# Moving the weighting of the first eight expert tiles from VectorE to ScalarE

## Chip, cores and metric

The kernel runs on one core of a Trainium2 chip. The metric is the device time of one execution in microseconds (us); lower is better. Engines are named as the profile names them: PE is TensorE's matmul, PEld its weight load, DVE is VectorE, ACT is ScalarE, POOL is GpSimd, SP is SyncE, which issues DMAs.

## What is computed

The network is a deformable convolution block, an attention layer and a mixture of experts on 1024 tokens of 256 channels, all in fp32. The change lies in the last part alone. There each token takes two of eight experts, and the result of an expert is scaled by the token's weight for it and added:

```python
def body(acc, params):
    wg, wv, wo, we = params
    hidden = jax.nn.silu(xf @ wg) * (xf @ wv)
    return (acc + we[:, None] * (hidden @ wo), None)
out, _ = jax.lax.scan(body, jnp.zeros_like(xf), (w_gate, w_value, w_out, combine.T))
```

## The kernel before

Tokens are not multiplied by all eight experts. They are scattered into a table in HBM (`routed`), sorted by expert, and the expert loop works through 23 tiles of 128 rows. The first eight tiles are one of each expert, in a fixed order, and are written out in the program; from tile 8 on the expert of a tile is read from a small table (`tile_e`) by a register load on each engine.

The kernel is written with one program per engine, hand-ordered, and semaphores between them. In the expert loop each engine runs a function `step(s, ...)` for tile s, and part of a step's work is on tile s-1 or s+1. Matmuls use each operand in two parts: a high part, rounded by ScalarE, and a low part, the rest, which VectorE subtracts. What each engine does in step s, in order:

- **PE**: the six gate products of tile s (L960, L964, L968), the transposes of the hidden rows of tile s-1 (L977) and of the input rows of tile s+1 (L938), the six value products of tile s (again L960, L964, L968), then `down(s-1)`: twelve products into a PSUM bank (L987 with the high part of the hidden rows, L990 with their low part, L993 with the low part of the output weights). The last of L993 raises `yo_mm`.
- **ACT**: `silu(s)` (L1276), the high part of the hidden rows of tile s-1 (L1282), the high part of the rows of tile s+1 (L1270), in steps 3 to 6 one high part of the up-weights of a later expert (`up_high`, L1199), then `down_high(s)` (L1264), the high part of the output weights of tile s. `down_high(s)` waits for `yo_mm` of tile s-1, since `down(s-1)` reads the same buffer.
- **DVE**: `hidden_low(s-1)` (L1760), `rows_in(s+1)` (L1748), the product `hidden(s)` (L1756), one low part of the up-weights (`up_low`, L1447), `weighted(s-1)` (L1772), `down_low(s)` (L1743), which waits for `down_high(s)`, and in steps 1, 2, 4, 5 and 6 a second `up_low`. PE's value products of the next step, or its gate products, wait for these `up_low` results as long as the up-weights of an expert are first met; from step 7 on there are none left.
- **POOL**: `add(j)` (L495), an indirect DMA that adds the weighted rows of tile j to the output in HBM. It waits for the weighted rows, and for the add of tile j-1 to have landed. When it is issued it raises `add_turn`, for which the weighting of the next tile waits (its buffer has two slots).

`weighted(j)` reads the PSUM bank of `down(j)`, multiplies each row by the token's weight (one number per partition, which came with the rows in `xg`) and writes `y_moe`. Its semaphore `yo_ev` is waited for by POOL's `add`, by PE's `down` two tiles later (the bank) and by SP's loads of rows (the slot in `xg`).

Of the kernel before, what the change touches and what calls it, by code (L numbers as in the profile page):

```python
# [45 lines left out]
NSLOT = 4  # L46
# [67 lines left out]
def conv_attn_moe_kernel(nc, x, w1t, vec, rows, woff, w2r, w3t, wq, wk, wv, wo, gate_w, w_gate, w_value, w_out,  # L114
                         sel, grid, mats, out):
    ctx = ExitStack()
    with ctx:  # L117
# [160 lines left out]
        s_set fin_mm bias_mm bias_set gn2_st gn2_mm gn2_var gn2_rs gn2_ab relu2 c3_mm gn3_st gn3_mm gn3_var gn3_rs res3 y_cm  # L278
        tr1 t_cp ln1_var ln1_rs ln1_ab xn1 qk_mm vo_mm fold_mm qk_hi vo_hi qk_lo vo_lo fold_set xt1 xt1_ev xt1_lo q_mm v_mm q_ev q_lo v_ev sc_mm nmax exp_a e_tr e_ev ctx_mm
        t2_set ln2_var ln2_rs ln2_ab xn2 xt2 xt2_ev lg_mm lg_set lg_sub lg_exp picked_set rank_mm pos_set row_set slot_set cnt_mm table pad_row_set pads_set  # L280
        t2_st pad_st scat_issued scat_done gx0 gx1 gx2 gx3 xg_mm xg_hi xg_lo up_hi up_lo g_mm u_mm silu h_set ht_mm ht_hi ht_lo wo_hi wo_lo yo_mm yo_ev ids_turn ids_set add_turn added
        dve_chain zeros_set pool_z woff_z""".split()
        S = {n: ctx.enter_context(nc.semaphore(n)) for n in names}

        def wait_buffer(engine, name, n):

            if not isinstance(n, int) or n > 0:
                engine.wait_ge(S[name], n)

# [6 lines left out]
        def landed_at(j):  # L296

            return 16 * (j // NSLOT + 1)
# [45 lines left out]
        @block.sync  # L344
        def _(sp):
            xv = x.rearrange("(k p) t -> p k t", p=P)
            for b in range(B):
                cols = slice(b * HW, (b + 1) * HW)
                sp.dma_start(x_sb[:, :, cols], xv[:, :, cols]).then_inc(S[f"ld_x{b}"], 16)
            sp.dma_start(grid_sb[:], grid).then_inc(S["ld_off"], 16)  # L350

            sp.wait_ge(S["ld_off"], 112)
            for d in range(2):
                sp.dma_start(w3_sb[CB * d:CB * d + CB, :], w3t).then_inc(S["ld_w3"], 16)
            for dst, src in ((wq_sb, wq), (wk_sb, wk), (wv_sb, wv), (wo_sb, wo)):
                sp.dma_start(dst[:], src.rearrange("(k p) m -> p k m", p=P)).then_inc(S["ld_attn"], 16)
            sp.dma_start(rows_sb[:], rows).then_inc(S["ld_attn"], 16)
            sp.dma_start(gate_sb[:], gate_w.rearrange("(k p) m -> p k m", p=P)).then_inc(S["ld_router"], 16)
            def load_expert(dst, src, e, k, done):
                n = dst.shape[1] // NE  # L360
                sp.dma_start(dst[:, e * n:(e + 1) * n].rearrange("p (k f) -> p k f", k=k),
                             src[e].rearrange("(k p) f -> p k f", p=P)).then_inc(S[done], 16)

            for e in range(NE):
                load_expert(wg_all, w_gate, e, CT, "ld_up")
            for e in range(NEARLY):
                load_expert(wv_all, w_value, e, CT, "ld_up")

            sp.wait_ge(S["pads_set"], 2)
            sp.dma_start(routed[EMPTY:EMPTY + P, :], pad_rows[:]).then_inc(S["pad_st"], 16)  # L370

            sp.wait_ge(S["fin_mm"], 2 * K9)
            for e in range(NEARLY):
                load_expert(wo_all, w_out, e, FT, "ld_dn")

            for b in range(B):
                sp.wait_ge(S["t2_set"], TB * (b + 1))
                sp.dma_start(out[b * HW:(b + 1) * HW, :].rearrange("(i p) c -> p i c", p=P),
                             t_tok[:, TB * b:TB * (b + 1), :]).then_inc(S["t2_st"], 16)
            sp.dma_start(out[T:T + P, :], t_tok[:, 0, :]).then_inc(S["t2_st"], 16)  # L380

            sp.wait_ge(S["pad_row_set"], 1)
            for e in range(0, NE, 2):
                row = sp.value_load(pad_row[0:1, e:e + 1], min_val=0, max_val=EMPTY - P)
                sp.dma_start(routed[bass.ds(row, P), :], pad_rows[:]).then_inc(S["pad_st"], 16)

            def load_rows(j, slot_, row):

                wait_buffer(sp, "xg_mm", j - NSLOT + 1)
                wait_buffer(sp, "yo_ev", j - NSLOT + 1)  # L390
                wait_buffer(sp, "ids_set", j - NSLOT + 1)
                sp.dma_start(xg[:, slot_, :], routed[row, :]).then_inc(S[f"gx{slot_}"], 16)

            def load_first(j):
                load_rows(j, j % NSLOT, slice(ORDER[j] * REGION, ORDER[j] * REGION + P))

            def load_more(j, slot_):

                row = sp.value_load(tile_row[0:1, bass.ds(j - NE, 1)], min_val=0, max_val=EMPTY)
                load_rows(j, slot_, bass.ds(row, P))  # L400

            sp.wait_ge(S["pad_st"], 16 * (NE + 1))
            sp.wait_ge(S["scat_done"], 16 * TT * TOPK)
            for j in range(NSLOT):
                load_first(j)

            for e in range(NEARLY, NE):
                load_expert(wv_all, w_value, e, CT, "ld_up2")
            for e in range(NEARLY, NE):
                load_expert(wo_all, w_out, e, FT, "ld_dn2")  # L410
            for j in range(NSLOT, NE):
                load_first(j)
            sp.wait_ge(S["table"], 1)
            for j in range(NE, FIRST + 1):
                load_more(j, j % NSLOT)
            with sp.Fori(0, LOOPS) as i:
                for u in range(NSLOT):
                    load_more(NSLOT * i + FIRST + 1 + u, (FIRST + 1 + u) % NSLOT)
            sp.wait_ge(S["added"], 16 * NTILE)

        @block.gpsimd
        def _(pool):
# [64 lines left out]

            def add(j, slot_):

                pool.wait_ge(S["yo_ev"], j + 1)  # L490
                pool.wait_ge(S["ids_set"], j + 1)
                wait_buffer(pool, "added", 16 * j)

                pool.sem_inc(S["add_turn"], 1)
                pool.indirect_dma_start(out, bass.IndirectOffsetOnAxis(ap=ids[:, slot_:slot_ + 1], axis=0), y_moe[:, slot_, :], None,  # L495
                                        compute_op=ALU.add).then_inc(S["added"], 16)
# [27 lines left out]
        def _(pe):  # L524
# [455 lines left out]
            def down(j, slot_):  # L980
                o = pb[6 + slot_][:, 0:C]

                wait_buffer(pe, "yo_ev", j - 1)
                pe.wait_ge(S["ht_hi"], j + 1)
                pe.wait_ge(S["wo_hi"], j + 1)
                for f in range(FT):
                    pe.matmul(o, hT[:, 0, f, :], wo_r[:, 0, f * C:(f + 1) * C], start=(f == 0), stop=False)  # L987
                pe.wait_ge(S["ht_lo"], j + 1)
                for f in range(FT):
                    pe.matmul(o, hT[:, 1, f, :], wo_r[:, 0, f * C:(f + 1) * C], start=False, stop=False)  # L990
                pe.wait_ge(S["wo_lo"], j + 1)
                for f in range(FT):
                    last = pe.matmul(o, hT[:, 0, f, :], wo_r[:, 1, f * C:(f + 1) * C], start=False, stop=(f == FT - 1))  # L993
                last.then_inc(S["yo_mm"], 1)
# [34 lines left out]
        def _(act):  # L1029
# [226 lines left out]
            def down_high(j):  # L1256

                if isinstance(j, int) and j < NE:
                    e = ORDER[j]
                    act.wait_ge(S["ld_dn" if e < NEARLY else "ld_dn2"], 16 * (NEARLY if e < NEARLY else NE - NEARLY))  # L1260
                else:
                    e = act.value_load(tile_e[0:1, bass.ds(j - NE, 1)], min_val=0, max_val=NE - 1)
                wait_buffer(act, "yo_mm", j)
                act.activation(wo_r[:, 0, :], wo_all[:, bass.ds(e * (FT * C), FT * C)], ACT.Copy).then_inc(S["wo_hi"], 1)  # L1264
# [13 lines left out]
            def hidden_transposed(j):  # L1278
# [2 lines left out]
                act.wait_ge(S["ht_mm"], j + 1)  # L1281
                act.activation(hT[:, 0].rearrange("p f t -> p (f t)"), pb[5][:], ACT.Copy).then_inc(S["ht_hi"], 1)  # L1282

            def step(s, odd, halves=()):
                silu(s, odd)
                hidden_transposed(s - 1)
                rows_in(s + 1, 1 - odd)
                for n in halves:
                    up_high(n)
                down_high(s)  # L1290

            for n in range(4, HIGH_AHEAD):
# [13 lines left out]
        def _(dve):  # L1306
# [455 lines left out]

            def weighted(j, odd, slot_, landed):
                if isinstance(j, int) and j < NE:
                    e = ORDER[j]
                else:
                    e = dve.value_load(tile_e[0:1, bass.ds(j - NE, 1)], min_val=0, max_val=NE - 1)
                dve.wait_ge(S[f"gx{slot_}"], landed)

                wait_buffer(dve, "add_turn", j)  # L1770
                dve.wait_ge(S["yo_mm"], j + 1)
                dve.tensor_scalar(y_moe[:, odd, :], pb[6 + odd][:, 0:C], xg[:, slot_, bass.ds(e + (C + 1), 1)], None,  # L1772
                                  ALU.mult).then_inc(S["yo_ev"], 1)

            def step(s, odd, slot_, landed, halves=()):
                hidden_low(s - 1)
# [74 lines left out]
```

## Time and profile before

| | us |
|---|---|
| median of three runs (lowest, highest) | 284.61 (283.38, 284.95) |
| the profiled execution | 286.85 |
| its span, first to last instruction | 285.0 |
| busy: PE, DVE, ACT, POOL | 252.9, 201.5, 143.0, 96.2 |

The span is what the trace shows; the profiled execution's own time is 1.85 us longer than its span and 2.24 us above the median of the runs. Times in the rows below are from the start of the span. The expert loop begins at about 156 us. Busy times are counted per engine and may overlap; a matmul's end is modelled.

### The profile page before, as it was taken

The page shows a single profiled execution, that of the slowest core. Times are in us where ns is not written, and L with a number is a line of the kernel's source. Part 1 is how long each engine was busy: PE and PEld are TensorE (multiplying, and loading weights), DVE is VectorE, ACT ScalarE, POOL GpSimd, SP SyncE. Part 2 cuts the span into 40 slices and gives each one's busy share as a digit, 9 for nine tenths or more (in the row PEclk, how much of TensorE's full clock was granted, in tenths as well). Part 3 has the DMA queues.
Part 4 walks back from the last instruction along what each step waited for, and adds up shares of the span by engine and source line. Part 5 has one row for each costly group of instructions (what it writes and reads, how often), then busy time and mean ns, then how long its engine had stood idle before and what let it go on. Part 6 is the DMA issues. An engine that isn't in the chain of part 4 may idle for free. (4 is left out here: it accounts for less than half of the span.)

```text
span 285.0 us, 5013 instructions
## 1 busy us (share of the span) xinstructions
PE 252.9 (89%) x1468; PEld 202.5 (71%) x1469; DVE 201.5 (71%) x501; ACT 143.0 (50%) x252; POOL 96.2 (34%) x100
## 2 busy tenths in 40 slices
PE   7669899998997999998487899999999999999960
PEld 5457756654564789997365688777898888888850
DVE  0375876669689889897890599998666767576740
ACT  0162877665215786545419436744636354454520
POOL 3110353234012110117783032533443525353442
PEclk9988999999999899999759999999999999999985
DMA  7399990000029001104474923333333332434221
GB/s 213 87 347 372 386 370 12 0 0 2 0 79 349 17 0 37 39 1 134 153 198 120 312 38 49 57 44 52 57 44 68 46 58 53 56 57 56 38 32 23
DMA packets 24084, 28.89 MB, mean 101 GB/s; under 512 B 4096, under 2 KB 18944, under 8 KB 23936
## 3 DMA queue, kind: packets, MB, share of 16 engines
q1 hardware_dynamic: 16880, 20.25, 22.2%
q0 software_dynamic: 4368, 6.96, 13.7%
q10 hardware_dynamic: 2816, 1.43, 2.1%
q8 instruction: 10, 0.16, 0.3%
q14 instruction: 10, 0.08, 0.1%
HBM read 21.05 MB, written 7.59 MB: 100 GB/s over the span
## 5 line engine op out<-in xcount | busy, mean ns | idle before, releaser
L495 POOL DMA_INDIRECT out<-tiles,ids x23 | 43.3, 1883 | 76.8 <-DMA out<-tiles,ids 48.8
L1264 ACT ACTIVATE parts<-wo_all 128x1024 fp32r (+1 forms) x23 | 24.4, 1062 | 47.5 <-PE bank L993 47.5
L1743 DVE TENSOR_TENSOR parts<-wo_all,parts 128x1024 fp32r<-128x1024 f32 x23 | 28.2, 1226 | 11.6 <-ACT parts L1264 11.5
L960 PE MATMUL bank<-high,parts 128*128 (+1 forms) x92 | 31.0, 418 | 0.9 <-ACT parts L1270 0.9
L528 PE MATMUL bank<-pad_rows 128*128 128x256 f32 x90 | 26.5, 447 | 2.9 <-POOL pad_rows L423 1.1
L964 PE MATMUL bank<-high,parts 128*128 (+1 forms) x92 | 29.0, 396 | 0.0
L450 POOL TENSOR_TENSOR parts<-wv_all,parts 64x512 fp32r<-64x512 f32 x12 | 15.7, 1312 | 35.6 <-DVE parts L1377 24.0
L1396 DVE TENSOR_TENSOR wo_all<-bank,wo_all 128x512 f32<-128x512 f32 x36 | 23.0, 685 | 6.7 <-PE bank L617 5.3
L443 POOL TENSOR_TENSOR rstd<-var_e,neg_half 128x2 f32<-128x2 f32 (+2 forms) x13 | 9.9, 762 | 45.8 <-DVE var_e L1500 24.0
L528 PEld LDWEIGHTS bank<-pad_rows 128*128 128x128 f32 x90 | 19.6, 225 | 6.6 <-DMA routed<-xrow,slot 1.2
L460 POOL DMA_INDIRECT routed<-xrow,slot x16 | 18.7, 1171 | 12.1 <-DVE slot L1639 7.6
L1772 DVE TENSOR_SCALAR tiles<-bank,tiles 128x256 f32<-128x256 f32 x23 | 11.1, 483 | 15.7 <-PE bank L993 15.7
L766 PE MATMUL bank<-parts 128*128 128x256 f32 (+1 forms) x144 | 20.0, 290 | 1.3 <-ACT parts L1152 0.7
L632 PE MATMUL bank<-wo_all 128*64 128x256 f32 x144 | 19.5, 392 | 1.2 <-DVE wo_all L1396 1.0
L964 PEld LDWEIGHTS bank<-high,parts 128*128 128x128 f32 x92 | 17.1, 188 | 4.0 <-DVE parts L1748 0.3
L766 PEld LDWEIGHTS bank<-parts 128*128 128x128 f32 x144 | 18.0, 189 | 2.1 <-ACT parts L1152 0.9
L504 POOL COPY ids<-tiles 128x1 uint32<-128x1 uint32 x23 | 17.3, 754 | 4.2 <-issue 4.2
L1276 ACT ACTIVATE tiles<-bank 128x512 f32<-128x512 f32 x23 | 13.8, 600 | 9.1 <-PE bank L968 9.1
L1760 DVE TENSOR_TENSOR parts<-bank,parts 128x512 fp32r<-128x512 f32 x23 | 15.9, 690 | 2.1 <-ACT parts L1282 1.6
L990 PE MATMUL bank<-parts 128*128 128x256 f32 x92 | 15.5, 292 | 1.3 <-DVE parts L1760 1.3
L1084 ACT ACTIVATE wo_all<-bank 128x512 f32<-128x512 f32 x18 | 10.7, 596 | 11.5 <-PE bank L605 11.4
L987 PEld LDWEIGHTS bank<-parts 128*128 128x128 f32 x92 | 13.9, 188 | 3.5 <-DVE tiles L1772 1.5
(196 smaller groups left out, 558.7 us busy)
## 6 DMA issues: line engine op xcount, KB each, us to landing
wg_all<-in_w_gate SPq DMA_DIRECT2D x8, 512.0 KB, 9.8
wv_all<-in_w_value SPq DMA_DIRECT2D x8, 512.0 KB, 11.5
wo_all<-in_w_out SPq DMA_DIRECT2D x8, 512.0 KB, 6.8
tiles<-routed SPq DMA_DIRECT2D x24, 132.5 KB, 2.1
sel_om_sb<-in_sel POOLq DMA_DIRECT2D x1, 1152.0 KB, 7.0
x_sb<-in_x SPq DMA_DIRECT2D x4, 256.0 KB, 5.5
out<-t_tok SPq DMA_DIRECT2D x4, 256.0 KB, 2.4
routed<-pad_rows SPq DMA_DIRECT2D x5, 132.5 KB, 4.6
```

The source lines that it names most:

```text
L460: pool.indirect_dma_start(routed, bass.IndirectOffsetOnAxis(ap=slot[:, i, k:k + 1], axis=0), xrow[:, i, :], None).then_inc(S["scat_done"], 16)
L495: pool.indirect_dma_start(out, bass.IndirectOffsetOnAxis(ap=ids[:, slot_:slot_ + 1], axis=0), y_moe[:, slot_, :], None, compute_op=ALU.add ...
L504: pool.tensor_copy(ids[:, odd:odd + 1], xg[:, slot_, C:C + 1].bitcast(U32)).then_inc(S["ids_set"], 1)
L528: pe.matmul(pb[bank][:, 0:C], pad_rows[:, 0:P], pad_rows[:, 0:C], start=True, stop=True)
L632: last = pe.matmul(pb[6 + j][64 * h:64 * h + 64, 0:HW], y_sb[:, TB * (2 * j + h) + t, k * CB:(k + 1) * CB], s_sb[:, i % 2, t, h * HW:(h + ...
L766: last = pe.matmul(o, left(lp, k), right(rp, k), start=(third == 0 and k == 0), stop=(third == 2 and k == CT - 1))
L960: pe.matmul(o, xgT[:, slot_, 0, k * P:(k + 1) * P], w_high(k), start=(k == 0), stop=False)
L964: pe.matmul(o, xgT[:, slot_, 1, k * P:(k + 1) * P], w_high(k), start=False, stop=False)
L1264: act.activation(wo_r[:, 0, :], wo_all[:, bass.ds(e * (FT * C), FT * C)], ACT.Copy).then_inc(S["wo_hi"], 1)
L1396: ins = dve.tensor_tensor(s_sb[:, i % 2, t, :], pb[2 + 2 * (i % 2) + t][:], hx_sb[:, i % NHX, :], ALU.mult)
L1743: dve.tensor_tensor(wo_r[:, 1, :], wo_all[:, bass.ds(e * (FT * C), FT * C)], wo_r[:, 0, :].bitcast(F32), ALU.subtract).then_inc(S["wo_lo"], 1)
L1760: dve.tensor_tensor(hT[:, 1].rearrange("p f t -> p (f t)"), pb[5][:], hT[:, 0].rearrange("p f t -> p (f t)").bitcast(F32), ALU.subtract).t ...
```

## The change

The weighting of tiles 0 to 7 becomes an ACT instruction, a Copy with the token's weight as its per-partition scale. It stands in ACT's `step(s)` between `up_high` and `down_high(s)`. DVE's `weighted` returns at once for those tiles; its first own one is tile 8. Since two engines now produce the signal, the first eight tiles use a semaphore of their own (`yo_first`), and those who wait choose by the tile's number.

```diff
+        def wait_output(engine, n):
+
+            if isinstance(n, int) and 0 < n <= NE:
+                engine.wait_ge(S["yo_first"], n)
+            elif not isinstance(n, int) or n > NE:
+                engine.wait_ge(S["yo_ev"], n)
...
-                wait_buffer(sp, "yo_ev", j - NSLOT + 1)
+                wait_output(sp, j - NSLOT + 1)
...
-                pool.wait_ge(S["yo_ev"], j + 1)
+                wait_output(pool, j + 1)
...
-                wait_buffer(pe, "yo_ev", j - 1)
+                wait_output(pe, j - 1)
...
+            def weighted(j, odd, slot_, landed):
+
+                act.wait_ge(S[f"gx{slot_}"], landed)
+                wait_buffer(act, "add_turn", j)
+                act.wait_ge(S["yo_mm"], j + 1)
+                at = ORDER[j] + C + 1
+                act.activation(y_moe[:, odd, :], pb[6 + odd][:, 0:C], ACT.Copy,
+                               scale=xg[:, slot_, at:at + 1]).then_inc(S["yo_first"], 1)
+
             def step(s, odd, halves=()):
                 silu(s, odd)
                 hidden_transposed(s - 1)
                 rows_in(s + 1, 1 - odd)
                 for n in halves:
                     up_high(n)
+                if isinstance(s, int) and s <= NE:
+                    weighted(s - 1, 1 - odd, (s - 1) % NSLOT, landed_at(s - 1))
                 down_high(s)
...
             def weighted(j, odd, slot_, landed):
                 if isinstance(j, int) and j < NE:
-                    e = ORDER[j]
-                else:
-                    e = dve.value_load(tile_e[0:1, bass.ds(j - NE, 1)], min_val=0, max_val=NE - 1)
+                    return
+                e = dve.value_load(tile_e[0:1, bass.ds(j - NE, 1)], min_val=0, max_val=NE - 1)
...
                 dve.tensor_scalar(y_moe[:, odd, :], pb[6 + odd][:, 0:C], xg[:, slot_, bass.ds(e + (C + 1), 1)], None,
-                                  ALU.mult).then_inc(S["yo_ev"], 1)
+                                  ALU.mult).then_inc(S["yo_ev"], NE + 1 if isinstance(j, int) and j == NE else 1)
```

On ACT, before, in steps 3 and 4 (`parts<-wo_all` is `down_high`, `high<-wg_all` is `up_high`, `tiles<-bank` at L1276 is `silu`, `parts<-bank` are the two high parts):

```order
L1270 ACTIVATE parts<-bank 128x256 [waits xg_mm,u_mm]
L1199 ACTIVATE high<-wg_all 128x1024 [waits t2_st]
L1264 ACTIVATE parts<-wo_all 128x1024 [waits yo_mm,ld_dn]
L1276 ACTIVATE tiles<-bank 128x512 [waits g_mm,h_set]
L1282 ACTIVATE parts<-bank 128x512 [waits ht_mm,yo_mm]
L1270 ACTIVATE parts<-bank 128x256 [waits xg_mm,u_mm]
L1199 ACTIVATE high<-wv_all 128x1024 [waits ld_up2]
L1264 ACTIVATE parts<-wo_all 128x1024 [waits yo_mm,ld_dn]
```

And the same place now:

```order
L1277 ACTIVATE parts<-bank 128x256 [waits xg_mm,u_mm]
L1206 ACTIVATE high<-wg_all 128x1024 [waits t2_st]
L1297 ACTIVATE tiles<-bank,tiles 128x256 [waits yo_mm,add_turn,gx2]
L1271 ACTIVATE parts<-wo_all 128x1024 [waits yo_mm,ld_dn]
L1283 ACTIVATE tiles<-bank 128x512 [waits g_mm,h_set]
L1289 ACTIVATE parts<-bank 128x512 [waits ht_mm,yo_mm]
L1277 ACTIVATE parts<-bank 128x256 [waits xg_mm,u_mm]
L1206 ACTIVATE high<-wv_all 128x1024 [waits ld_up2]
L1297 ACTIVATE tiles<-bank,tiles 128x256 [waits yo_mm,add_turn,gx3]
L1271 ACTIVATE parts<-wo_all 128x1024 [waits yo_mm,ld_dn]
```

The weighting (now L1297) waits for the same `yo_mm` as the `down_high` that follows it, and stands ahead of it.

On DVE, before, in step 2 and the beginning of step 3 (L1772 is `weighted`, L1743 `down_low`, L1447 `up_low`, L1760 `hidden_low`):

```order
L1447 TENSOR_TENSOR wv_low<-wv_all,high 128x1024 [waits up_hi]
L1772 TENSOR_SCALAR tiles<-bank,tiles 128x256 [waits yo_mm,add_turn,gx1]
L1743 TENSOR_TENSOR parts<-wo_all,parts 128x1024 [waits wo_hi]
L1447 TENSOR_TENSOR wg_low<-wg_all,high 128x1024 [waits up_hi]
L1760 TENSOR_TENSOR parts<-bank,parts 128x512 [waits ht_hi]
```

And now:

```order
L1465 TENSOR_TENSOR wv_low<-wv_all,high 128x1024 [waits up_hi]
L1761 TENSOR_TENSOR parts<-wo_all,parts 128x1024 [waits wo_hi]
L1465 TENSOR_TENSOR wg_low<-wg_all,high 128x1024 [waits up_hi]
L1778 TENSOR_TENSOR parts<-bank,parts 128x512 [waits ht_hi]
```

On DVE one instruction is gone, and the next, `down_low`, still waits for `wo_hi`, which ACT's `down_high` raises.

On ACT in step 8 the register load for the table of experts stood ahead of the wait for `yo_mm`; now the weighting of tile 7 stands ahead of it:

```order
L1277 ACTIVATE parts<-bank 128x256 [waits xg_mm,u_mm]
L1297 ACTIVATE tiles<-bank,tiles 128x256 [waits yo_mm,add_turn,gx3]
L1269 TENSOR_LOAD tile_e
L1269 ISA x2
L1271 ISA [waits yo_mm]
L1271 ACTIVATE parts<-wo_all 128x1024
```

Before, the same rows without L1297: the load (L1262 there) followed `rows_in` directly.

## Rows read from the trace of the kernel before

**Rows 1.** Busy time by engine: steps 1 to 6, one later step, an earlier stretch.

```profile
core 0: us, PE busy (x) PEld busy (x) DVE busy (x) ACT busy (x) POOL busy (x), PEclk, DMA share, GB/s
166.31:199.06 32.75, 30.25 (x181) 25.38 (x180) 30.71 (x41) 18.06 (x29) 13.16 (x12) 1.00 0.32 50
208.94:213.82 4.88, 4.88 (x31) 4.31 (x31) 3.37 (x6) 2.31 (x4) 1.95 (x2) 1.00 0.38 56
92.00:94.00 2.00, 2.00 (x7) 1.52 (x5) 1.90 (x12) 0.69 (x2) 0.53 (x1) 0.50 0.51 164
```

**Rows 2.** The chain that ended last, step 4 and where it leaves PE.

```profile
181.71 1.07 ACT parts L1264
182.81 1.23 DVE parts L1743
184.03 1.14 DVE wv_low L1447
185.22 0.72 PE bank L968 x2
...
187.46 1.07 ACT parts L1264
...
200.37 4.69 DMA out<-tiles,ids
```

**Rows 3.** POOL's adds (L495): all of them, their releasers, that of tile 5.

```profile
L495 POOL DMA_INDIRECT out<-tiles,ids x23: 1563/1857/2407, 167.6 to 279.5; - x23
...
  DMA out<-tiles,ids: 48.8, 17
  DVE tiles L1772: 28.0, 6
...
194.89 2.11 POOL L495 DMA_INDIRECT out<-tiles,ids  x1 [3.46 <-DVE tiles L1772]
```

**Rows 4.** DVE in order of time: start, duration, what, [idle before <-releaser].

```profile
167.08 1.23 DVE L1743 TENSOR_TENSOR parts<-wo_all,parts 128x1024 fp32r<-128x1024 f32 x1 [0.28 <-ACT parts L1264]
...
172.01 0.48 DVE L1772 TENSOR_SCALAR tiles<-bank,tiles 128x256 f32<-128x256 f32 x1
172.52 1.23 DVE L1743 TENSOR_TENSOR parts<-wo_all,parts 128x1024 fp32r<-128x1024 f32 x1
...
179.36 0.69 DVE L1760 TENSOR_TENSOR parts<-bank,parts 128x512 fp32r<-128x512 f32 x1 [0.19 <-ACT parts L1282]
```

**Rows 5.** ACT in order of time, in the attention part and in the expert loop.

```profile
121.82 0.84 ACT L1161 ACTIVATE parts<-bank,early 128x256 fp32r<-128x256 f32 x2 [0.77 <-PE bank L766]
122.56 0.60 ACT L1173 ACTIVATE wv_all<-bank 128x512 f32<-128x512 f32 x1
...
165.98 1.06 ACT L1264 ACTIVATE parts<-wo_all 128x1024 fp32r<-128x1024 f32 x1 [2.17 <-PE bank L993]
167.37 0.60 ACT L1276 ACTIVATE tiles<-bank 128x512 f32<-128x512 f32 x1 [0.33 <-PE bank L968]
...
171.42 1.07 ACT L1264 ACTIVATE parts<-wo_all 128x1024 fp32r<-128x1024 f32 x1 [2.68 <-PE bank L993]
...
173.79 0.39 ACT L1270 ACTIVATE parts<-bank 128x256 fp32r<-128x256 f32 x1
174.05 1.07 ACT L1199 ACTIVATE high<-wg_all 128x1024 fp32r<-128x1024 f32 x1
```

**Rows 6.** PE in order of time: one earlier pause, then `down` in steps 2 to 4.

```profile
88.84 2.31 PE L677 MATMUL bank<-z_sb,w_sb 64*128 64x256 f32 x8 [1.15 <-ACT z_sb L1089]
...
170.09 0.74 PE L990 MATMUL bank<-parts 128*128 128x256 f32 x4 [0.30 <-DVE parts L1760]
...
175.53 0.74 PE L990 MATMUL bank<-parts 128*128 128x256 f32 x4 [0.30 <-DVE parts L1760]
...
180.50 0.64 PE L990 MATMUL bank<-parts 128*128 128x256 f32 x4
```

**Rows 7.** DVE's weighting in the page's groups: mean ns, idle before it.

```profile
L1772 DVE TENSOR_SCALAR tiles<-bank,tiles 128x256 f32<-128x256 f32 x23 | 11.1, 483 | 15.7 <-PE bank L993 15.7
```

**Rows 8.** ACT's register load of the table of experts: ns min/median/max.

```profile
L1262 ACTq TENSOR_LOAD <-tile_e x15: 273/279/293, 201.1 to 269.7; - x15
```

More of the change, by code:

```diff
@@ L280, in conv_attn_moe_kernel @@
         t2_set ln2_var ln2_rs ln2_ab xn2 xt2 xt2_ev lg_mm lg_set lg_sub lg_exp picked_set rank_mm pos_set row_set slot_set cnt_mm table pad_row_set pads_set
-        t2_st pad_st scat_issued scat_done gx0 gx1 gx2 gx3 xg_mm xg_hi xg_lo up_hi up_lo g_mm u_mm silu h_set ht_mm ht_hi ht_lo wo_hi wo_lo yo_mm yo_ev ids_turn ids_set add_turn added
+        t2_st pad_st scat_issued scat_done gx0 gx1 gx2 gx3 xg_mm xg_hi xg_lo up_hi up_lo g_mm u_mm silu h_set ht_mm ht_hi ht_lo wo_hi wo_lo yo_mm yo_first yo_ev ids_turn ids_set add_turn added
         dve_chain zeros_set pool_z woff_z""".split()
         S = {n: ctx.enter_context(nc.semaphore(n)) for n in names}
+        def wait_output(engine, n):
[3 more added lines that the diff above has]
+                engine.wait_ge(S["yo_ev"], n)
         def wait_buffer(engine, name, n):
```

## The prediction

> **What bounds the kernel now.** I read the busy times by stretch first, then the chain that ended last, then the engines in order of time along that chain.
>
> Over steps 1 to 6 of the expert loop (32.75 us) PE is busy 30.25 us, DVE 30.71 and ACT only 18.06; in a later step PE is busy for all of its 4.88 us [rows 1]. So six steps that PE alone could do in 6 x 4.88 = 29.3 us take 3.5 us longer, and DVE looks like the reason: it is nearly full, and ACT has room. The sum by engine would say that taking work off DVE helps. It does not say in which order the work waits.
>
> The chain that ended last does [rows 2]. In step 4 it goes: ACT's `down_high` from 181.71, DVE's `down_low` from 182.81, DVE's second `up_low` from 184.03, PE's value products from 185.22 (which need that low part), the rest of PE's step, and then the next `down_high` at 187.46. That is a ring of 5.75 us through three engines. DVE's `weighted` is not in it. The reader should see why: `down_high` and `weighted` are released by the same signal, `yo_mm`, and run side by side on two engines. `down_high` takes 1.07 us and `weighted` 0.48 [rows 2, 4], and `down_low` behind them needs the longer one.
>
> DVE in order of time shows it from the other side. In step 1 `down_low` starts at 167.08 after DVE idled 0.28 us for ACT's L1264. In step 2 `weighted` ran at 172.01 and `down_low` started at 172.52 with no pause [rows 4]; but `down_high` ran from 171.42 for 1.07 us, to 172.49 [rows 5], so there too ACT was done only 0.03 us before. DVE is full in these steps, yet its `weighted` mostly fills a time in which it would have waited for ACT.
>
> From tile 7 on another chain binds: POOL's adds. Of 23 adds 6 waited for DVE's weighting, 17 for the add before [rows 3]; the last DVE-released one is that of tile 6, whose DMA is at 200.37 [rows 2], and from there the adds follow one another to 279.5 [rows 3]. So the end of the kernel lies a nearly fixed time behind the weighting of tile 6, and what steps 1 to 6 lose or gain goes to the end one to one.
>
> **The change part by part.**
>
> *Taken from DVE:* eight instructions of 483 ns [rows 7], 3.9 us. On the ring they are worth nothing by the above: where DVE idled for ACT it idles longer, and in step 2 it gets to `down_low` at 172.01 instead of 172.52 and waits for `down_high`. If that cover were gone, the gain would be 0.51 us in a step (the distance from `weighted` to the next start in step 2 [rows 4]).
>
> *Added to ACT:* eight instructions on 128x256 from PSUM with one per-partition operand, each directly ahead of `down_high`. ACT idles long before `down_high` (2.17 and 2.68 us in steps 1 and 2 [rows 5]), but that idle time is the wait for `yo_mm`, for which the weighting waits as well, so none of it hides the new instruction. `down_high` starts later by the distance between two ACT starts. The nearest row is L1161, the same size, also from PSUM, with one per-partition operand (there the bias): two of them start at 121.82 and the next instruction at 122.56 [rows 5], 0.74 for two, so **0.37 us** for one. The lower bound is L1270, the same size without such an operand, after which ACT starts again in 0.26 us (173.79 to 174.05 [rows 5]). The upper bound is one without any overlap with the next: two of L1161 take 0.84 with the second starting at 0.37, so 0.47. I take 0.37. The Trainium skill, in "ScalarE: Activation LUTs", section "What ACT_TABLE_LOAD costs", puts an ACTIVATE with immediates at 186 ns plus 0.833 ns an element, 93 ns more for each per-partition operand and 93 ns less for the overlap of neighbours; for 256 elements that is an estimate of 0.40 us, and the five steps below would cost 2.0 us by it instead of 1.85; the 0.37 of the rows is near it, and the rows decide.
>
> *Which steps pay.* Queued behind the weighting on ACT stand `down_high(s)`, `silu(s+1)`, then the high part of the hidden rows. For each step I follow who waits:
>
> - Step 1: `down_high` 0.37 later, so `down_low` at 167.08 [rows 4] 0.37 later, the second `up_low` and `hidden_low` behind it too, and PE's L990, which at 170.09 had waited 0.30 for `hidden_low` [rows 6]. Paid: 0.37.
> - Step 2: the same path, to L990 at 175.53, again 0.30 waited for `hidden_low` [rows 6]; `down_low` was ready 0.03 after `down_high`, which I neglect. Paid: 0.37.
> - Step 3 has no second `up_low`. L990 at 180.50 waited for nothing [rows 6]; `hidden_low` before it started at 179.36 after 0.19 idle and took 0.69 [rows 4], done at 180.05, 0.45 ahead of PE. Its slack is 0.19 + 0.45 = 0.64, more than 0.37. Paid: nothing.
> - Steps 4, 5 and 6: the ring of [rows 2] as it stands; PE's value products wait for the second `up_low`. Paid: 0.37 each.
> - Step 7 has no `up_low` and later steps have PE full [rows 1]. In step 8 ACT's register load, 0.28 us [rows 8], now runs after `yo_mm` instead of while waiting for it, so that `down_high(8)` is perhaps 0.6 us late (an estimate: twice the load, with the register steps behind it). Nothing of tile 8 is wanted from it until a whole step later, and only `hidden_low` stands queued behind. Bounds 0 and 0.6; I take 0, since PE waits for nothing there.
>
> *`silu`* after `down_high`: ACT idled 0.33 us before it (167.37 [rows 5]), so a `down_high` 0.37 later moves it by some 0.04, and its reader, `hidden`, comes after PE's value products anyway. *The wait for `add_turn`*: the add of tile 5 is issued at 194.89 [rows 3], 5.5 us ahead of that of tile 6, and by then the weighting of tile 6 may run; it is not what comes last. *The semaphores* are renamed, and PE, SP and POOL wait at the same places; I cost this at nothing. *Earlier rows for the add:* ACT writes them some 0.47 after `yo_mm`, DVE 0.48; nothing.
>
> **Sum:** 5 x 0.37 = 1.85 us, carried by the adds to the end. The profiled execution, 286.85 us, would become 288.7. It lies 2.24 above the median of the runs, and I carry the difference over: 284.61 + 1.85 = **286.5 us**, 0.65% slower. By the bounds of the one price: 5 x 0.26 = 1.3 gives 285.9, and 5 x 0.47 + 0.6 = 2.95 gives 287.6. About 0.5%, 1.4 us, is what a measurement of this kernel can tell from no change: its three runs span 1.57 us.
>
> **The rivals.**
>
> *A, faster: DVE is the bound, and gets back 0.51 us a step.* For it: DVE is busy 30.71 of 32.75 us [rows 1]. It decides if DVE reaches `down_low` after ACT is done, that is if `weighted` and not `down_high` comes last. The weighting leaves DVE in all six steps; six times 0.51 is 3.1, below the 3.5 that PE's floor allows: 281.5 us. The Trainium skill has such a rule in "Perfetto Trace Analysis", section "Optimizing Scalar/DVE Operations": where DVE is saturated, work that either engine can do may be handed to ScalarE. By that rule the change would bring the 3.1 us. Against: the 0.28 idle before `down_low`, the tie of 0.03 in step 2, and the chain without L1772. Chance 0.10.
>
> *B, no change: the 0.37 is hidden.* For it: ACT is busy 18.06 of 32.75 us [rows 1]; if the two ACT instructions overlapped almost wholly, or DVE's new idle time let a later split start earlier, the ring would not grow. Against: ACT runs its instructions in order, and DVE's order has the waiting instruction first. 284.6 us. Chance 0.12.
>
> *C, slower by more: PE's clock falls.* PE's pauses in steps 4 to 6 grow by 0.37 each. After a pause of 1.15 us at 87.7 to 88.84 [rows 6] the granted clock was 0.50, the 1.2 GHz level, from 92 to 94 us [rows 1], while in steps 1 to 6 it stayed at 1.00 (2.4 GHz). Two such microseconds cost 1 us of work each; in each of three steps that is 3 more: 289.5 us. Against: steps 1 to 6 have pauses already, and none of them lowered it. Chance 0.08.
>
> **How the numbers follow.** The forecast has 0.70. Of it about four fifths lie above 1.4 us (a price over 0.28 a step), the rest below. Slower by over 0.5%: 0.70 x 0.8 + 0.08 = 0.64, which I put at 0.62 for the scatter of the runs; faster: A, 0.10; within: the rest, 0.28. The forecast's own range is 285.9 to 287.6. For 8 in 10 I take in B at the low end and a little beyond the upper bound: 284.5 to 288.0, leaving out A and most of C.
>
> **What the profile after would show.** ACT's new row of about 0.47 us right after `yo_mm`, and `down_high` 0.37 behind its start. DVE idle before `down_low` in each of steps 1 to 6, 0.85 us or more (the 0.51 that `weighted` took, the 0.37, and the 0.28 or nothing from before). PE's pauses at L990 (steps 1, 2) near 0.67 instead of 0.30, and at L968 (steps 4 to 6) 0.37 longer. Steps 1 to 6 at 34.6 us instead of 32.75, with 17 adds released by the add before, as now. It would be wrong if DVE starts `down_low` without idling, if `down_high` starts within 0.2 us of the weighting, or if the adds bind from an earlier tile.

## The result, and the profile after

The changed kernel took 287.28 us (median of 22 runs, 284.87 to 289.94), the kernel before, run beside it, 285.28 (22 runs, 282.73 to 287.59). The ratio is **1.0072, 95% interval 1.0048 to 1.0096**: slower by 2.0 us. The forecast was 1.0065 and 1.85 us. The ratios leave out the runs that lie over 1.5% above the fastest of their kernel; the medians are of all runs.

The profiled executions start the expert loop at different times (the part ahead of it is not touched by the change), so I compare stretches. The mark is `yo_mm`, the end of `down` on PE, seen as the start of the first ACT instruction that it releases. Before, that was `down_high`; tile 0's is at 165.98 [rows 5], those of tiles 6, 7 and 8 are these (ACT in order of time, kernel before):

```profile
199.02 1.06 ACT L1264 ACTIVATE parts<-wo_all 128x1024 fp32r<-128x1024 f32 x1 [3.03 <-PE bank L993]
...
203.97 1.06 ACT L1264 ACTIVATE parts<-wo_all 128x1024 fp32r x1 [2.17 <-PE bank L993]
...
208.82 1.06 ACT L1264 ACTIVATE parts<-wo_all 128x1024 fp32r x1 [2.14 <-PE bank L993]
```

After, ACT in order of time (L1297 is the weighting, L1271 `down_high`, L1283 `silu`):

```profile
164.41 0.47 ACT L1297 ACTIVATE tiles<-bank,tiles 128x256 f32<-128x256 f32 x1 [2.17 <-PE bank L1000]
164.78 1.05 ACT L1271 ACTIVATE parts<-wo_all 128x1024 fp32r<-128x1024 f32 x1
165.79 0.60 ACT L1283 ACTIVATE tiles<-bank 128x512 f32<-128x512 f32 x1
...
199.33 0.48 ACT L1297 ACTIVATE tiles<-bank,tiles 128x256 f32<-128x256 f32 x1 [3.42 <-PE bank L1000]
...
204.19 0.47 ACT L1297 ACTIVATE tiles<-bank,tiles 128x256 f32<-128x256 f32 x1 [2.13 <-PE bank L1000]
204.87 1.06 ACT L1271 ACTIVATE parts<-wo_all 128x1024 fp32r x1 [0.20 <-issue]
...
209.31 1.06 ACT L1271 ACTIVATE parts<-wo_all 128x1024 fp32r x1 [2.13 <-PE bank L1000]
```

From tile 0 to tile 6 it was 199.02 - 165.98 = 33.04 us, and is 199.33 - 164.41 = **34.92**: 1.88 more. The weighting takes the place at which `down_high` stood, with the same 2.17 us of idle time ahead of it, and `down_high` follows 0.37 us after its start. `silu` still comes 1.38 us after `yo_mm` (1.39 before [rows 5]).

DVE, in order of time, now idles before each `down_low` (L1761; compare [rows 4]):

```profile
165.86 1.23 DVE L1761 TENSOR_TENSOR parts<-wo_all,parts 128x1024 fp32r<-128x1024 f32 x1 [1.04 <-ACT parts L1271]
...
171.67 1.23 DVE L1761 TENSOR_TENSOR parts<-wo_all,parts 128x1024 fp32r<-128x1024 f32 x1 [0.79 <-ACT parts L1271]
```

Eight instructions were taken from it and it became idler, not quicker. PE's pauses grew by the same amount (L997 and L975 are the L990 and L968 of before; compare [rows 6]): 0.30 became 0.67 and 0.69, the value products of step 4 now wait 1.01 instead of 0.64, and in step 3 there is still no wait. PE in order of time, first the value products of step 4 before, then the changed kernel:

```profile
185.22 0.72 PE L968 MATMUL bank<-wv_low,parts 128*128 128x512 f32 x2 [0.64 <-DVE wv_low L1447]
```

```profile
168.88 0.74 PE L997 MATMUL bank<-parts 128*128 128x256 f32 x4 [0.67 <-DVE parts L1778]
...
174.69 0.74 PE L997 MATMUL bank<-parts 128*128 128x256 f32 x4 [0.69 <-DVE parts L1778]
...
179.64 0.64 PE L997 MATMUL bank<-parts 128*128 128x256 f32 x4
...
184.75 0.73 PE L975 MATMUL bank<-wv_low,parts 128*128 128x512 f32 x2 [1.01 <-DVE wv_low L1465]
```

The chain that ended last shows the ring of [rows 2] with its new link. It appears as 0.33 us of "issue" ahead of `down_high`, with only 0.04 under the weighting's own name: the chain follows starts, and an instruction behind another on its engine is shown with no releaser. A reader who only sums the chain by line would miss it.

```profile
180.28 0.49 PE bank L1000 x4
...
180.88 0.04 ACT tiles L1297
180.92 0.33 issue
181.25 1.06 ACT parts L1271
...
182.34 1.23 DVE parts L1761
183.56 1.15 DVE wv_low L1465
...
184.75 0.73 PE bank L975 x2
```

The stretch by engine (columns as in [rows 1]; PE's granted clock is still 1.00) and POOL's adds (compare [rows 3]):

```profile
164.41:199.33 34.92, 30.52 (x182) 25.58 (x181) 28.52 (x35) 20.16 (x34) 14.47 (x12) 1.00 0.30 47
```

```profile
L502 POOL DMA_INDIRECT out<-tiles,ids x23: 1562/1814/2438, 165.7 to 279.7; - x23
...
  DMA out<-tiles,ids: 39.2, 14
  ACT tiles L1297: 34.4, 8
  DVE tiles L1789: 3.4, 1
```

The adds now follow one another from tile 9 on, no longer from tile 7. The last one starts at 279.75, 115.34 us behind tile 0's `yo_mm`; before it was 279.51 - 165.98 = 113.53. That is 1.81 more, close to the 1.88 that steps 1 to 6 lost, but not by that path alone: the add of tile 8, from which the adds now bind, was issued 1.36 us later than before (46.33 us behind the mark instead of 44.97), and the fourteen steps from it to the last add took 69.01 us instead of 68.56. The later steps of the loop (4.88 us [rows 1]) and the adds (4.90 us each before) run at nearly the same pace, so the end follows tile 6 closely wherever the adds begin to bind: in the table below the two differ by at most 0.32 us.

### The profile page after: what moved, and what is told of

It reads as the page before. It is cut to its first block and busy times, and to the rows that moved or that the text cites. A ratio compares the mean times of both kernels' runs of the same rounds, so it can differ in the third digit from the quotient of the medians.

```text
span 285.4 us, 5013 instructions
## 1 busy us (share of the span) xinstructions
PE 250.7 (88%) x1468; PEld 201.2 (70%) x1469; DVE 198.0 (69%) x493; ACT 145.3 (51%) x260; POOL 97.7 (34%) x100
## 5 line engine op out<-in xcount | busy, mean ns | idle before, releaser
L502 POOL DMA_INDIRECT out<-tiles,ids x23 | 41.1, 1786 | 77.0 <-DMA out<-tiles,ids 39.2
L1761 DVE TENSOR_TENSOR parts<-wo_all,parts 128x1024 fp32r<-128x1024 f32 x23 | 28.2, 1225 | 19.3 <-ACT parts L1271 19.3
L1271 ACT ACTIVATE parts<-wo_all 128x1024 fp32r (+1 forms) x23 | 24.3, 1058 | 30.4 <-PE bank L1000 30.2
L535 PE MATMUL bank<-pad_rows 128*128 128x256 f32 x90 | 28.2, 471 | 3.2 <-DMA routed<-xrow,slot 1.1
L535 PEld LDWEIGHTS bank<-pad_rows 128*128 128x128 f32 x90 | 21.1, 243 | 7.5 <-DMA routed<-xrow,slot 1.5
L511 POOL COPY ids<-tiles 128x1 uint32<-128x1 uint32 x23 | 21.2, 921 | 4.7 <-issue 4.7
L773 PEld LDWEIGHTS bank<-parts 128*128 128x128 f32 x144 | 18.0, 189 | 2.1 <-ACT parts L1159 0.9
L975 PE MATMUL bank<-wv_low,parts 128*128 (+1 forms) x46 | 14.7, 400 | 3.0 <-DVE wv_low L1465 3.0
L1283 ACT ACTIVATE tiles<-bank 128x512 f32<-128x512 f32 x23 | 13.8, 599 | 6.6 <-PE bank L975 6.6
L997 PE MATMUL bank<-parts 128*128 128x256 f32 x92 | 15.1, 286 | 2.1 <-DVE parts L1778 2.1
L1789 DVE TENSOR_SCALAR tiles<-bank,tiles 128x256 f32<-128x256 f32 x15 | 7.3, 484 | 13.2 <-PE bank L1000 13.2
```

What stands on the lines that cost most here:

```text
L511: pool.tensor_copy(ids[:, odd:odd + 1], xg[:, slot_, C:C + 1].bitcast(U32)).then_inc(S["ids_set"], 1)
L535: pe.matmul(pb[bank][:, 0:C], pad_rows[:, 0:P], pad_rows[:, 0:C], start=True, stop=True)
L773: last = pe.matmul(o, left(lp, k), right(rp, k), start=(third == 0 and k == 0), stop=(third == 2 and k == CT - 1))
L975: last = pe.matmul(o, xgT[:, slot_, 0, k * P:(k + 1) * P], low[:, bass.ds(e * (CT * FE) + k * FE, FE)], start=False, stop=(k == CT - 1))
L1761: dve.tensor_tensor(wo_r[:, 1, :], wo_all[:, bass.ds(e * (FT * C), FT * C)], wo_r[:, 0, :].bitcast(F32), ALU.subtract).then_inc(S["wo_lo"], 1)
```

## The experiments

Eight kernels, two of them run twice, each compared with the kernel before on the same chip. In the table all stretches begin at tile 0's `yo_mm` and end at that of tile 6, at that of tile 8, and at the start of the last add (us, one profiled execution each); the ratio is of the times, with its 95% interval.

| | to tile 6 | to tile 8 | to the last add | ratio to before |
|---|---|---|---|---|
| before | 33.04 | 42.84 | 113.53 | 1 |
| the change | 34.92 | 44.90 | 115.34 | 1.0072 [1.0048, 1.0096] |
| e1_behind | 33.28 | 43.10 | 113.88 | 1.0010 [0.9988, 1.0033] |
| e2_spare | 34.73 | 44.77 | 115.49 | 1.0084 [1.0051, 1.0118] |
| e3_eight_columns | 33.04 | 42.87 | 113.63 | 1.0015 [0.9984, 1.0045] |
| e4_paying_tiles | 34.93 | 44.69 | 115.37 | 1.0063 [1.0034, 1.0092] |
| e5_free_tiles | 33.07 | 42.89 | 113.41 | 0.9962 [0.9928, 0.9996] |
| e6_split_first | 30.96 | 40.86 | 111.43 | 0.9917 [0.9878, 0.9956] |
| e6_again | 30.96 | 40.86 | 111.47 | 0.9933 [0.9900, 0.9966] |
| e7_split_first_act | 29.34 | 39.63 | 110.11 | 0.9855 [0.9806, 0.9905] |
| e7_again | 29.34 | 39.72 | 110.15 | 0.9902 [0.9864, 0.9940] |
| e8_split_first_behind | 29.26 | 39.05 | 109.71 | 0.9849 [0.9803, 0.9894] |

### The same instruction behind `down_high`

```diff
                 for n in halves:
                     up_high(n)
-                if isinstance(s, int) and s <= NE:
-                    weighted(s - 1, 1 - odd, (s - 1) % NSLOT, landed_at(s - 1))
                 down_high(s)
+                if isinstance(s, int) and s <= NE:
+                    weighted(s - 1, 1 - odd, (s - 1) % NSLOT, landed_at(s - 1))
```

> ACT's weighting stands behind down_high(s) instead of ahead of it; all else as in the change. Measure: the time from yo_mm of tile 0 to yo_mm of tile 6 (33.04 us before, 34.92 after the change, by the starts of ACT's first instruction behind each). Theory (the cost is the place in the ring yo_mm, down_high, down_low, up_low): 33.0 us, since down_high starts right after yo_mm again; the rows for the adds are ready about 0.95 us later than before, so the whole is between no change and +0.95 us against the kernel before. Rival (the extra ACT instruction or its PSUM read costs the time wherever it stands): 34.9 us and +1.9 us as in the change.

Measured: 33.28 us and no change in the time (0.9988 to 1.0033). In step 5, ACT in order of time:

```profile
182.91 1.06 ACT L1271 ACTIVATE parts<-wo_all 128x1024 fp32r<-128x1024 f32 x1 [2.13 <-PE bank L1000]
183.88 0.45 ACT L1297 ACTIVATE tiles<-bank,tiles 128x256 f32<-128x256 f32 x1
```

`down_high` starts with `yo_mm` again and the weighting runs behind it. The engine is the same, the work is the same, and so are the renamed semaphores; 1.64 of the 1.88 us are gone. The place was the cost. The remaining 0.24 us lie in the five steps with a second `up_low`: it takes 1.26 to 1.28 us here instead of 1.22. Why it does was not tried.

### The cost alone

```diff
+            def spare(j):
+
+                act.wait_ge(S["yo_mm"], j + 1)
+                act.activation(spare_y[:], mats_sb[:, 0:2, :].rearrange("p a b -> p (a b)"), ACT.Copy,
+                               scale=mats_sb[:, 4, 0:1]).then_inc(S["spare"], 1)
...
+                if isinstance(s, int) and s <= NE:
+                    spare(s - 1)
                 down_high(s)
```

> The kernel before with DVE's weighting in place, and on ACT a spare Copy of 128x256 from SBUF with a per-partition scale ahead of down_high(s) in steps 1 to 8, released by yo_mm; nothing reads its result. Cost alone, no relief. Theory (DVE's relief is worth nothing): about what the change costs, by the rows of such a Copy from SBUF 0.40 us a start, five steps, 2.0 us: from yo_mm of tile 0 to that of tile 6 35.0 us, time +2.0 us. Rival (the relief gave back part, and the instruction costs more than the change shows): longer than the change by the relief, 35.4 us or more and +2.5 us or more.

Measured: 34.73 us and 1.0084. DVE kept its weighting here, and the loss is close to that of the change. ACT of this kernel in step 5, in order of time, shows `down_high` 0.41 us after the spare copy's start, the price that was expected; the ring grew by only 0.34 a step (1.69 over five), so the stretch is 0.27 us below the expected 35.0. I did not follow up that difference.

```profile
185.94 0.51 ACT L1288 ACTIVATE spare_y<-mats_sb 128x256 f32<-128x256 f32 x1 [2.37 <-PE bank L994]
186.35 1.04 ACT L1265 ACTIVATE parts<-wo_all 128x1024 fp32r<-128x1024 f32 x1
```

So the added instruction alone costs about what the change costs (1.69 against 1.88 us, and it reads SBUF instead of PSUM), and the relief of DVE gave nothing back that can be seen. The next run takes the relief by itself.

### The relief alone

```diff
-                dve.tensor_scalar(y_moe[:, odd, :], pb[6 + odd][:, 0:C], xg[:, slot_, bass.ds(e + (C + 1), 1)], None,
+                cols = 8 if isinstance(j, int) and j < NE else C
+                dve.tensor_scalar(y_moe[:, odd, 0:cols], pb[6 + odd][:, 0:cols], xg[:, slot_, bass.ds(e + (C + 1), 1)], None,
                                   ALU.mult).then_inc(S["yo_ev"], 1)
...
             dve.wait_ge(S["scat_issued"], 1)
+            link(dve.tensor_copy(y_moe[:].rearrange("p a b -> p (a b)"), mats_sb[:, 0:4, :].rearrange("p a b -> p (a b)")))
```

> The kernel before with DVE's weighting of tiles 0 to 7 cut to 8 of 256 channels (the other channels of these tiles are left out; the buffer is filled once ahead of the loop). Relief alone, no cost on ACT. Theory: nothing, 33.0 us from yo_mm of tile 0 to that of tile 6 and within 0.3 us of the kernel before, with DVE idling longer before down_low; at most 0.03 us in step 2. Rival (DVE is the bound): about 0.3 to 0.4 us less in each of six steps, 31 us, and 2 us faster.

Measured: 33.04 us, the same to the hundredth, and 1.0015 with no change inside the interval. DVE of this kernel in step 2, in order of time, where before there was no pause [rows 4]:

```profile
170.27 1.22 DVE L1743 TENSOR_TENSOR parts<-wo_all,parts 128x1024 fp32r<-128x1024 f32 x1 [0.27 <-ACT parts L1264]
```

All that DVE gained by the shorter weighting became idle time ahead of `down_low`. Rival A, DVE as the bound, falls here: its 31 us and 2 us of gain did not come. This matters most in step 2, where the chain of the kernel before does pass through the weighting:

```profile
172.01 0.48 DVE tiles L1772
172.52 1.23 DVE parts L1743
```

That step took 5.43 us before and takes 5.43 us here, so ACT was last there too.

### Which steps pay

```diff
+        ON_ACT = (0, 1, 3, 4, 5)
...
-                if isinstance(s, int) and s <= NE:
+                if isinstance(s, int) and s - 1 in ON_ACT:
                     weighted(s - 1, 1 - odd, (s - 1) % NSLOT, landed_at(s - 1))
```

> Of the eight tiles only 0, 1, 3, 4 and 5 are weighted by ACT, those of steps 1, 2, 4, 5 and 6; tiles 2, 6 and 7 stay on DVE. Theory (only these five steps pay): 34.9 us from yo_mm of tile 0 to that of tile 6, +1.9 us, as the whole change. Rival (each weighting on ACT costs alike, an eighth of it each): +1.2 us.

> Of the eight tiles only 2 and 6 are weighted by ACT, those of steps 3 and 7, which by the theory do not pay; the other six stay on DVE. Theory: 33.0 us from yo_mm of tile 0 to that of tile 6, as before, and within 0.3 us of the kernel before. Rival (each weighting on ACT costs alike): 33.3 us or more, and +0.5 us.

The second is the same edit with `ON_ACT = (2, 6)`. Measured to tile 6: 34.93 us with the five tiles, 33.07 with the two. In ACT's order of time of e5, step 3 has the weighting ahead of `down_high` as everywhere, and the next `yo_mm` comes at 178.40, 4.85 us after it; the step takes no longer than PE alone needs [rows 1]:

```profile
173.55 0.47 ACT L1303 ACTIVATE tiles<-bank,tiles 128x256 f32<-128x256 f32 x1 [1.76 <-PE bank L1006]
173.92 1.05 ACT L1277 ACTIVATE parts<-wo_all 128x1024 fp32r<-128x1024 f32 x1
178.40 1.06 ACT L1277 ACTIVATE parts<-wo_all 128x1024 fp32r<-128x1024 f32 x1 [1.17 <-PE bank L1006]
```

So the price is paid where a second `up_low` closes the ring, not by each instruction. By time alone e4 cannot be told from an even share (its interval, 1.0034 to 1.0092, holds 1.0042, 1.2 us of 284.3); the trace decides it. The time of e5 is a little below the kernel before (0.9928 to 0.9996), about 1 us by its middle, where its trace shows 0.12 us less to the last add. I had expected no more than 0.3 and take no gain from it.

### Opening the ring

If the ring through ACT is what costs, then DVE's order is what closes it: the second `up_low`, for which PE waits, stands behind `down_low`, which waits for ACT and which nobody needs until a step later. Put ahead of it:

```diff
                 weighted(s - 1, 1 - odd, slot_, landed)
-                down_low(s)
                 for n in halves[1:]:
                     up_low(n)
+                down_low(s)
```

> The kernel before with DVE's order changed in steps 1, 2, 4, 5 and 6: the second up_low stands ahead of down_low, so that it no longer waits for ACT's down_high. Weighting stays on DVE. Theory: the ring through ACT is open, and DVE's own work binds, 5.44 us a step with two up_low (the unbroken step 2 of the kernel before): 32.0 us from yo_mm of tile 0 to that of tile 6, -1.0 us in the time. Rival (the ring was not what bound): no change.

> The changed kernel with the same new order of DVE, so weighting on ACT ahead of down_high and the second up_low ahead of down_low. Theory: with the ring open DVE binds, and taking the weighting from it now counts: 5.44 - 0.51 = 4.93 us a step, near PE's floor of 4.88, so about 29.6 us from yo_mm of tile 0 to that of tile 6; the time falls by 2.5 to 3.3 us against the kernel before, the less the earlier the adds bind. Rival (the weighting on ACT costs in any order): 1.9 us slower than the kernel with the new order alone.

Measured: 30.96 us with the weighting on DVE, 29.34 with it on ACT. Both are faster than the kernel before, and by more than expected: 1.0 us was expected of the first, and it is 2.1 in the trace; 2.5 to 3.3 of the second, and it is 3.4 to the last add. DVE of e6 in order of time, step 5:

```profile
184.02 0.48 DVE L1772 TENSOR_SCALAR tiles<-bank,tiles 128x256 f32<-128x256 f32 x1
184.42 1.22 DVE L1447 TENSOR_TENSOR wv_low<-wv_all,high 128x1024 fp32r<-128x1024 f32 x1
185.55 1.22 DVE L1743 TENSOR_TENSOR parts<-wo_all,parts 128x1024 fp32r<-128x1024 f32 x1
...
189.34 0.48 DVE L1772 TENSOR_SCALAR tiles<-bank,tiles 128x256 f32<-128x256 f32 x1
```

DVE runs without a pause, 5.32 us from one weighting to the next. My 5.44 was from step 2 of the kernel before, where the next instruction after the weighting started 0.51 later because it waited for ACT [rows 4, 5]; here it starts after 0.40. That explains about 0.6 us of the miss over five steps; the rest lies in steps 1 and 4, which took only 5.06 and 5.08 us. Now DVE is the bound, and now the weighting's place on DVE counts. By engine (busy times as in [rows 1]), first e6, then e7:

```profile
163.10:194.06 30.96, 30.74 (x181) 25.85 (x180) 30.32 (x41) 18.32 (x29) 15.55 (x12) 1.00 0.30 49
```

```profile
165.72:195.06 29.34, 29.29 (x181) 25.35 (x179) 27.84 (x35) 20.28 (x35) 11.68 (x12) 1.00 0.34 55
```

In e7 PE is busy 29.29 of 29.34 us: the floor that PE sets. PE's 30.74 us in e6 are no such floor, since a matmul's end is modelled and the same products take 29.29 in e7. **Over steps 1 to 6 the same move, weighting from DVE to ACT, costs 1.88 us with DVE's old order and gains 1.62 with the new one.** To see how much of it reaches the time, both were run again side by side, with a third that has the weighting behind `down_high` too:

> Repetition of the kernel before with the new order of DVE, on the same chip as the next: 31.0 us from yo_mm of tile 0 to that of tile 6, and 2 us faster than the kernel before.

> Repetition of the changed kernel with the new order of DVE: 29.3 us, and by the difference of these two 1.6 us faster than the one with the weighting on DVE, if nothing behind them binds earlier; 3.6 us faster than the kernel before. Rival (the adds take it back): as fast as the one before it within 0.5 us.

> New order of DVE, and the weighting on ACT behind down_high(s) instead of ahead of it. Theory: with the ring open it does not matter on which side of down_high it stands: 29.3 to 29.4 us from yo_mm of tile 0 to that of tile 6, as with it ahead, and within 0.5 us of that kernel in time (rows for the adds some 0.6 us later). In the closed ring the same move was worth 1.6 us. Rival (the place matters in any order): 1 us or more apart.

The stretches to tile 6 repeat to the hundredth. The times: medians 282.60 and 281.36 us in the repetition, 282.24 and 280.93 the first time, so 1.2 and 1.3 us apart; by the ratios it is 0.9 and 1.8 us. The intervals against the kernel before overlap (0.9900 to 0.9966 and 0.9864 to 0.9940 in the repetition), so the difference of the two rests on the trace more than on the times. Of the 1.62 us, the trace has 1.14 to 1.23 left at tile 8, since the rest went in steps 7 and 8, and 1.32 at the last add: less than the 1.6 expected, more than the rival's 0.5.

Those 1.32 us are not the ring's alone. In e6 20 of the 23 adds waited for the add before, from tile 3 on, so the end there hangs on the adds and not on the ring; in e7 it was 14, from tile 9 on. In e7 the adds of tiles 3 to 5 also issued faster (1.75 to 1.84 us instead of 1.99 to 2.52). How much of the gain in time is owed to that was not tried. ACT of e8 around step 8, in order of time:

```profile
195.32 1.06 ACT L1271 ACTIVATE parts<-wo_all 128x1024 fp32r x1 [2.15 <-PE bank L1000]
196.29 0.46 ACT L1297 ACTIVATE tiles<-bank,tiles 128x256 f32<-128x256 f32 x1
...
200.18 1.06 ACT L1271 ACTIVATE parts<-wo_all 128x1024 fp32r x1 [2.15 <-PE bank L1000]
```

Here step 8 takes 4.86 us as before the change, since the register load is done before `yo_mm` comes; in the changed kernel and in e7 it takes 5.12 and 5.11. With the open ring the side of `down_high` does not matter up to tile 6 (29.26 against 29.34), as expected, and behind it step 8 is cheaper. e8 has the lowest ratio of all, 0.9849 (0.9803 to 0.9894; median 280.56 us against 284.70 of the kernel before). Its last add comes 0.40 to 0.44 us before that of e7, within the 0.5 expected; the times do not tell the two apart (e7: 0.9855 and 0.9902).

## Why the prediction was right, and where it missed

- **The ring.** Right: `down_high` 0.37 us behind the weighting's start, five steps pay, step 3 does not; 1.85 us forecast, 1.88 in the trace to tile 6, 2.0 in the time. e1 showed that it is the place, e2 that the instruction alone costs about as much, e4 and e5 which steps pay. Rival B fell with it: nothing hid the 0.37.
- **Nothing from DVE's relief.** Right, and shown by e3 apart from the rest. With it rival A fell, although DVE was the engine with the highest busy share in steps 1 to 6. One of its grounds was read wrongly: "the chain without L1772" holds for the other steps, not for step 2. The rule that a saturated DVE may hand work to ScalarE (the Trainium skill, "Perfetto Trace Analysis", section "Optimizing Scalar/DVE Operations") agrees with e7, where DVE had been the bound and the move gained 1.62 us. In the kernel before, PE waited for DVE's `up_low` and `hidden_low`, but DVE itself had waited for ACT ahead of `down_low`.
- **The price.** 0.37 from a row with a bias operand held for a scale operand, to the hundredth; that the two operands cost alike was a guess that held. The estimate from the Trainium skill ("ScalarE: Activation LUTs", section "What ACT_TABLE_LOAD costs"), 0.40, was 0.03 above it.
- **Step 8, mis-sized.** I bounded the register load's effect by 0 and 0.6 and took 0. `down_high(8)` came 0.68 after the weighting's start, just above the upper bound for its delay, and step 8 grew from 4.85 to 5.12 us. `hidden_low(8)` got late enough to make PE wait (it ended at 207.90, PE's L997 started at 207.96), which I had excluded because PE had no pause there before; no pause is not the same as room. In the kernel before `hidden_low(8)` was done 0.44 us ahead of PE, and after the change it started 0.56 later behind `yo_mm`. This is the slack that I had worked out for step 3 and not for step 8. e4, which leaves tile 7 on DVE, has step 8 at 4.86 us.
- **The adds.** I wrote that 17 of them would go on following the add before. It was 14: with the loop slower, three more waited for their rows, and the adds bound from tile 9. So the end did not hang on tile 6 as I had it; that it moved by 1.81, so near to the 1.85 of the sum, with step 8's 0.27 left out, is in part luck.
- **DVE's idle time** was forecast at 0.85 us or more in each step; it was 0.79 in step 2. The term of 0.51 was too large: where nothing had to wait for ACT, in e6, the next instruction started 0.40 after the weighting, and 0.40 + 0.37 is 0.77. So rival A's 0.51 a step held 0.1 of waiting for ACT as well.
- **Rival C** fell: PE's pauses grew to 1.0 us and the granted clock stayed at 1.00.

## What to carry to other kernels

A busy share says who is full, not who is waited for last: before moving an instruction off the fullest engine, look at what else the signal that releases it releases, and which of these the next stage needs. Idle time right before an instruction is no room for another one that waits for the same signal; here the free place was behind it, not ahead. And where such a move loses, ask which order closes the ring: over steps 1 to 6, opening it turned the same move from a loss of 1.88 us into a gain of 1.62.

## What the runs showed of the hardware beside that

A register load that stands behind an instruction waiting on a semaphore was not done ahead of time: after the change ACT's first one ran at 204.2, just after the weighting's start at 204.19; before, it ran at 201.1 [rows 8], ahead of `yo_mm` at 203.97. In the changed kernel ACT then sat 0.20 us idle on "issue", and `down_high` started 0.68 us after the weighting instead of 0.37. POOL's issue of an add took 1.56 to 1.62 us for tiles 0 to 7 after the change; before, for the same tiles, it took 1.82 to 2.41. In e5 it took 1.57 and 1.56 for the two tiles weighted by ACT and 1.87 to 2.56 for the other six. But it is not simply a matter of which engine weights the tile: in e2 and e3 DVE weighted tiles 6 and 7, and their adds issued in 1.56. What makes the difference was not tried.
